# Adding an attention output bias on GpSimd instead of by a matmul, and moving a rotated sum to another buffer

### What does this kernel compute?

```python
x = x + attention_0(layernorm(x), ctx)   # 16 heads of 16
x = x + cos_sin_ffn(layernorm(x))
x = x + attention_1(layernorm(x), ctx)
x = x + quantised_ffn(x)

def attention(x, ctx):
    q, k, v = split(x @ Wq + bq), split(ctx @ Wk + bk), split(ctx @ Wv + bv)
    q, k = rotary(q), rotary(k)          # layer 1: q * cos + rotate_half(q) * sin
    y = softmax(q @ k.T / 4) @ v
    return merge(y) @ Wo + bo
```

### Which lines change?

The bias matmul and its two operands go. A new GpSimd operation, xb, adds the bias to the batch's rows of `x_res` in place, after the layer norm has read them and long before xa adds the projection. In layer 1 the sum rb3 is written to `kqr` instead of `kq`; hh and hl read it there. So qe and ke, which write `kq`, wait for the sum instead of for the low part, and the rotation transfer, which writes `kqr`, waits for the low part instead of for the sum. The other slots, the banks and the order of the work are as before; `BANK`, `HELD` and `DRAIN` are written in a longer form that gives the same banks and the same waits.

```diff
+    PLACE[0]: "xb": (2, 9)      PLACE[1]: "xb": (0, 8)
...
+    turned = kqr if rope else kq
...
                     for n in due("rot", i, k):
                         sp.wait_ge(sem["act_k"], n + 1)
                         sp.wait_ge(sem["act_q"], n + 1)
-                        after(sp, sem["sum"], n - lo)
+                        after(sp, sem["pool_low"], n)
...
+                for n in due("xb", i, k):
+                    pool.wait_ge(sem["bo"], 1)
+                    pool.wait_ge(sem["pool_xn"], n + 1)
+                    xr = x_res[:, 2 * (n - lo):2 * (n - lo) + 2, :]
+                    pool.tensor_tensor(xr, xr, bo[:, :].unsqueeze(1).to_broadcast([P, NT, D]), ALU.add).then_inc(sem["pool_b"], 1)
...
-                        pool.tensor_tensor(kq[:, :, :, :], kq[:, :, :, :], kqr[:, :, :, :], ALU.add).then_inc(sem["sum"], 1)
+                        pool.tensor_tensor(turned, kq[:, :, :, :], kqr[:, :, :, :], ALU.add).then_inc(sem["sum"], 1)
                 for n in due("hl", i, k):
                     pool.wait_ge(sem["high_kq"], n + 1)
-                    pool.tensor_tensor(KQ_LOW, kq[:, :, :, :], KQ_HIGH.bitcast(F32), ALU.subtract).then_inc(sem["pool_low"], 1)
+                    pool.tensor_tensor(KQ_LOW, turned, KQ_HIGH.bitcast(F32), ALU.subtract).then_inc(sem["pool_low"], 1)
...
         def project_rows(x, t, act):
-            if x == "o":
-                pe.matmul(bank[x][:, t, :], pick[:, :], bohl[:, :], start=True, stop=False)
...
                     for n in due(f"{x}e", i, k):
                         act.wait_ge(sem[f"pe_{x}"], n + 1)
-                        after(act, sem["pool_low"], n)
+                        after(act, sem["pool_low"], lo if rope else n)
+                        if rope:
+                            after(act, sem["sum"], n - lo)
...
-                        act.activation(KQ_HIGH, kq[:, :, :, :], ACT.Copy).then_inc(sem["high_kq"], 1)
+                        act.activation(KQ_HIGH, turned, ACT.Copy).then_inc(sem["high_kq"], 1)
...
                 for n in due("xa", i, k):
                     dve.wait_ge(sem["pe_o"], n + 1)
+                    dve.wait_ge(sem["pool_b"], n + 1)
```

More of the change, by code:

```diff
@@ L72 @@
 PLACE = (
[15 rows of a table removed]
[11 rows of a table added]
      "xa": (-3, 9), "bn": (-3, 15), "ag": (-3, 15), "ex": (-3, 13)},
 )
+PAIR = (
+    (0, 1, 2, 3, 4, 5, 6, 7, 8, 9, 10, 11, 12, 13, 14, 15),
+    (0, 1, 2, 3, 4, 5, 6, 7, 8, 9, 10, 11, 12, 13, 14, 15),
+)
 BANK = (
-    {"xT": 0, "q": 0, "k": 0, "v": 2, "mT0": 2, "mT1": 2, "o": 1},
-    {"xT": 0, "q": 1, "k": 2, "v": 1, "mT0": 1, "mT1": 2, "o": 0},
[6 rows of a table added]
 )
 HELD = (
[6 rows of a table removed]
[50 rows of a table added]
 )
@@ L149, in __init__ @@
         self.bo = sb("bo", [P, D])
-        self.bohl = sb("bohl", [P, D], F32R)
-        self.pick = sb("pick", [P, P], F32R)
         self.bst = sb("bst", [P, 16, 6])
@@ L161, in __init__ @@
         self.misc = [ps(f"misc{j}", [P, KT, S]) for j in range(3)]
+        self.banks = [t[:, j, :, :] for t in (self.s_bank, self.t_bank) for j in range(2)] + [t[:, :, :] for t in (self.eo, *self.misc)]
 def attention(core, layer, sem, f_sem, tiles, w, x_res, stats, extent, consts, src, scratch):
@@ L180, in attention @@
     negm, mhi, mT, less_high, den, rden = tiles.negm, tiles.mhi, tiles.mT, tiles.less_high, tiles.den, tiles.rden
-    bqk, bvc, bo, bohl, pick, bst, mvt = tiles.bqk, tiles.bvc, tiles.bo, tiles.bohl, tiles.pick, tiles.bst, tiles.mvt
+    bqk, bvc, bo, bst, mvt = tiles.bqk, tiles.bvc, tiles.bo, tiles.bst, tiles.mvt
     kq, kqr, cs = tiles.kq, tiles.kqr, tiles.cs
@@ L191, in attention @@
     nmr, rstd = stats[:, :, 0], stats[:, :, 1]
[L192 to L195, removed]
+    misc, bank = tiles.misc, {n: tiles.banks[j] for n, j in BANK[layer].items()}
+    turned = kqr if rope else kq
     ident, eps = consts["ident"], consts["eps"]
@@ L200, in attention @@
     sem = dict(sem, **core.sems(f"L{layer}", "b_load w_load rstd ones_set bvx ones0 pe_bo bo whl_q whl_k whl_v whl_o"
-                                + (" rot prod sum" if rope else " lora lora_w less v_set eo_set pick high_c"
+                                + (" rot prod sum" if rope else " lora lora_w less v_set eo_set high_c"
                                    " x_load0 x_load1 x_load2 x_load3 x_load4 ident")))
@@ L215, in attention @@
     weights = 16 * 4 * (1 if rope else 3)
-    lora_banks = (misc[0], misc[1], s_bank[0], s_bank[1])
+    lora_banks = (misc[0], misc[1], tiles.banks[0], tiles.banks[1])
     LOADED = (0, 8, 22, 36, 50, TILES)
@@ L228, in sync_begin @@
             sp.wait_ge(sem["c_store"], 16 * lo)
+            sp.wait_ge(sem["pool_b"], lo)
         else:
@@ L340, in gpsimd_begin @@
             ins.then_inc(sem["v_set"], 1)
[L341 to L345, removed]
         else:
             pool.wait_ge(sem["pe_o"], lo)
-        pool.memset(bohl[:, :].bitcast(F32), 0.0).then_inc(sem["bo"], 1)
         pool.wait_ge(sem["b_load"], biases)
@@ L431, in tensor_begin @@
             pe.wait_ge(sem["ident"], 16)
-            pe.wait_ge(sem["pick"], 3)
             pe.wait_ge(sem["lora_w"], 4)
@@ L437, in tensor_begin @@
         mm.then_inc(sem["pe_bo"], 1)
-        pe.wait_ge(sem["bo"], 4)
+        pe.wait_ge(sem["bo"], 1)
         for n in "qkvo":
@@ L449, in read_out @@
                     of = n - back
-                    if other == "xT":
+                    if other[1:].isdigit():
+                        j = int(other[1:])
+                        pe.wait_ge(*{"s": (sem["dve_s"], 16 * of + j + 1), "t": (sem["act_p"], 16 * of + j + 1),
+                                     "p": (sem["act_eo"], 2 * of + j + 1)}[other[0]])
+                    elif other == "xT":
                         pe.wait_ge(sem["dve_xT"], of + 1)
@@ L465, in project_rows @@
         def project_rows(x, t, act):
-            if x == "o":
-                pe.matmul(bank[x][:, t, :], pick[:, :], bohl[:, :], start=True, stop=False)
             for j, (k, cw, ca) in enumerate((k, cw, ca) for cw, ca in TERMS for k in range(KT)):
-                mm = pe.matmul(bank[x][:, t, :], act[:, ca, k, P * t:P * (t + 1)], whl[x][:, cw, k, :], start=j == 0 and x != "o", stop=j == 5)
+                mm = pe.matmul(bank[x][:, t, :], act[:, ca, k, P * t:P * (t + 1)], whl[x][:, cw, k, :], start=j == 0, stop=j == 5)
             return mm
@@ L476, in scores @@
                 pe.wait_ge(sem[f"stack{h}"], 96 * (n + 1))
-            if rope and n == lo and k == 0:
-                pe.wait_ge(f_sem["act_sq"], B)
-            after(pe, sem["dve_s"], 16 * n + k - 1)
+            read_out(f"s{k}", n)
             rows = slice(64 * u, 64 * u + ROWS)
             for t in range(KT):
-                mm = pe.matmul(s_bank[k % 2][:, t, :], qst[n % 2][rows, j, t, P * qt:P * (qt + 1)], kst[n % 2][rows, j, t, :],
+                mm = pe.matmul(bank[f"s{k}"][:, t, :], qst[n % 2][rows, j, t, P * qt:P * (qt + 1)], kst[n % 2][rows, j, t, :],
                                start=True, stop=True)
@@ L492, in scores_T @@
                 pe.wait_ge(sem["ones0"], 64)
-                if rope:
-                    pe.wait_ge(f_sem["dve_xT"], B)
             if k % 8 == 0:
                 pe.wait_ge(sem[f"m_load{h}"], 16 * (n + 1))
-            after(pe, sem["act_p"], 16 * n + k - 1)
+            read_out(f"t{k}", n)
             rows = slice(64 * u, 64 * u + ROWS + 2)
             for t in range(KT):
-                mm = pe.matmul(t_bank[k % 2][:, t, :], kst[n % 2][rows, j, t, P * kt:P * (kt + 1)], qst[n % 2][rows, j, t, :],
+                mm = pe.matmul(bank[f"t{k}"][:, t, :], kst[n % 2][rows, j, t, P * kt:P * (kt + 1)], qst[n % 2][rows, j, t, :],
                                start=True, stop=True)
@@ L507, in step @@
             for k in range(16):
[L508 to L512, removed]
+                for j in (j for j, slot in enumerate(PAIR[layer]) if slot == k):
+                    first = scores(i + 1, j) if on(i + 1) else iter(())
+                    second = scores_T(i, j) if on(i) else iter(())
+                    for _ in range(KT):
+                        next(first, None)
+                        next(second, None)
                 for h in range(2):
@@ L561, in step @@
                                 pe.wait_ge(sem["act_v"], n + 1)
-                                after(pe, sem["act_eo"], 2 * n + h)
+                                read_out(f"p{h}", n)
                                 if n == 0 and h == 0:
@@ L567, in step @@
                                     head = HT * t + HJ * h + j
-                                    mm = pe.matmul(eo[SLOT * j:SLOT * j + VS, t, :], vext[n % 3][:, kt, VS * head:VS * (head + 1)],
+                                    mm = pe.matmul(bank[f"p{h}"][SLOT * j:SLOT * j + VS, t, :], vext[n % 3][:, kt, VS * head:VS * (head + 1)],
                                                    prob[h][:, kt, j, t, :], start=kt == 0, stop=kt == NT - 1)
@@ L591, in step @@
```

(34 more changed lines are left out.)

### What did one profiled run look like?

The page is one execution under the profiler, slowest core; times in us unless marked ns, Lnnn a source line. Parts: engine busy times, 40 slices in busy tenths (PEclk is TensorE's granted clock), DMA queues, the critical chain, the costliest instruction groups (busy, mean ns, idle before and its releaser), DMA issues.

```text
span 1866.7 us, 38162 instructions
## 1 busy us (share of the span) xinstructions
PE 1632.4 (87%) x13992; PEld 1240.0 (66%) x13992; DVE 1326.5 (71%) x2572; ACT 1202.9 (64%) x2131; POOL 885.0 (47%) x734
## 2 busy tenths in 40 slices
PE   5699999999999889868988988898889968996987
PEld 4567777777777567746666666666666547775977
DVE  5667777777777868745666666677666757876976
ACT  1267777767777668726666666676666636777875
POOL 3245555555555230235655666656666326532432
PEclk9699999999999989968999999999999778998999
DMA  8456666667677410055666766666666514553775
GB/s 251 90 138 160 157 160 152 168 155 159 159 153 161 110 60 1 23 115 123 150 141 145 148 145 139 138 151 150 143 147 144 121 50 169 217 245 125 257 251 181
DMA packets 151338, 273.02 MB, mean 146 GB/s; under 512 B 39776, under 2 KB 66016, under 8 KB 143968
## 3 DMA queue, kind: packets, MB, share of 16 engines
q1 hardware_dynamic: 151152, 270.57, 57.7%
HBM read 85.80 MB, written 55.57 MB: 76 GB/s over the span
## 4 chain that ended last, share of the span: by engine, by line
PE 44%; POOL 14%; DMA 13%; DVE 12%; issue 6%; SPq 6%; ACT 5%; POOLq 0%; DVEq 0%; ACTq 0%
PE L_misc L462 9%; PE L_s_bank L482 9%; PE L_eo L568 7%; DMA L_kqq<-L_kqq 7%; POOL L_kqq L364 6%; PE L_misc L469 6%; DVE L_negm L692 4%; DMA L_prob<-hidden_scratch 3%; SPq L260 3%; POOL L_kqq L408 3%; PE L_t_bank L500 2%; POOL L_cT L394 2%; PE L_t_bank L1128 2%; PE L_s_bank L838 2%; POOL L_hl L411 2%
## 5 line engine op out<-in xcount | busy, mean ns | idle before, releaser
L692 DVE TENSOR_REDUCE L_negm<-L_s_bank 128x2 f32<-128x512 f32 x1024 | 661.7, 682 | 365.2 <-PE L_s_bank L482 364.5
L592 ACT ACTIVATE L_prob<-L_t_bank 128x512 f32<-128x512 f32 x1024 | 573.9, 597 | 314.4 <-PE L_t_bank L500 305.3
L482 PE MATMUL L_s_bank<-L_kst,L_qst 48*128 48x256 f32 x2048 | 442.3, 327 | 61.5 <-DVE L_negm L692 45.7
L500 PE MATMUL L_t_bank<-L_qst,L_kst 50*128 50x256 f32 x2048 | 435.1, 325 | 25.0 <-ACT L_prob L592 20.1
L482 PEld LDWEIGHTS L_s_bank<-L_kst,L_qst 48*128 48x128 f32 x2048 | 302.1, 195 | 216.4 <-DVE L_negm L692 118.9
L500 PEld LDWEIGHTS L_t_bank<-L_qst,L_kst 50*128 50x128 f32 x2048 | 299.4, 195 | 39.5 <-ACT L_prob L592 28.5
L568 PE MATMUL L_eo<-L_prob,L_vext 128*17 128x256 f32 x4096 | 270.6, 395 | 3.4 <-ACT L_prob L592 3.3
L364 POOL TENSOR_TENSOR L_kqq<-L_kqq,L_z 128x1024 f32<-128x1024 f32 x64 | 151.0, 2381 | 164.1 <-DMA L_kqq<-L_kqq 164.1
L411 POOL TENSOR_TENSOR L_hl<-L_kqq,L_hl 128x1024 fp32r<-128x1024 f32 x64 | 152.1, 2377 | 62.3 <-ACT L_hl L624 59.5
L568 PEld LDWEIGHTS L_eo<-L_prob,L_vext 128*17 128x17 f32 x4096 | 102.8, 99 | 99.8 <-issue 13.3
L612 ACT ACTIVATE L_kqq<-L_misc,L_bqk 128x256 f32<-128x256 f32 x256 | 107.4, 474 | 73.1 <-PE L_misc L462 52.1
(11 more groups left out here) (200 smaller groups left out, 2753.7 us busy)
## 6 DMA issues: line engine op xcount, KB each, us to landing
L_kst<-L_hl SPq DMA_DIRECT2D x384, 128.0 KB, 3.4
L_qst<-L_hl SPq DMA_DIRECT2D x384, 128.0 KB, 4.1
hidden_scratch<-L_prob SPq DMA_DIRECT2D x28, 1024.0 KB, 3.8
L_prob<-hidden_scratch SPq DMA_DIRECT2D x18, 1024.0 KB, 6.3
c_scratch<-L_cT SPq DMA_DIRECT2D x32, 512.0 KB, 4.9
L_z<-r_scratch SPq DMA_DIRECT2D x64, 256.0 KB
L_cT<-c_scratch SPq DMA_DIRECT2D x32, 512.0 KB, 3.6
L_kqq<-L_kqq SPq DMA_DIRECT2D x64, 256.0 KB, 4.4
```

The costliest lines, as they stand in the source:

```text
L482: mm = pe.matmul(s_bank[k % 2][:, t, :], qst[n % 2][rows, j, t, P * qt:P * (qt + 1)], kst[n % 2][rows, j, t, :], start=True, stop=True)
L500: mm = pe.matmul(t_bank[k % 2][:, t, :], kst[n % 2][rows, j, t, P * kt:P * (kt + 1)], qst[n % 2][rows, j, t, :], start=True, stop=True)
L592: act.activation(prob[h][:, kt, j, :, :], t_bank[k % 2][:, :, :], ACT.Exp, scale=HD ** -0.5).then_inc(sem["act_p"], 1)
L692: dve.tensor_reduce(negm[:, h, 0, :].rearrange("p (j t q) -> p j t q", j=HJ, t=KT)[:, j, :, qt], s_bank[k % 2][:, :, :], AX.X, ALU.max, ne ...
```

### How fast was the old version?

| what | value |
| --- | --- |
| time, median of 3 (lowest to highest) | 1873.82 us (1870.23 to 1876.03) |
| the profiled execution's span | 1866.7 us |
| busy: TensorE, VectorE, ScalarE, GpSimd | 1632.4, 1326.5, 1202.9, 885.0 us |
| chain that ended last, by engine | TensorE 44%, GpSimd 14%, DMA 13%, VectorE 12%, issue 6%, transfer issues of SyncE 6%, ScalarE 5% |
| 100 to 600 us (layer 0): TensorE busy, GpSimd busy, granted clock | 483.85 us, 260.56 us, 1.00 |
| 1000 to 1460 us (layer 1): TensorE busy, GpSimd busy, granted clock | 409.25 us, 280.95 us, 0.94 |

### Faster or slower?

Run time went down by 0.66%.

| | before | after |
| --- | --- | --- |
| time, median of 7 each, side by side | 1871.44 us (1865.37 to 1876.03) | 1860.38 us (1854.59 to 1865.52) |
| ratio, 95% interval | | 0.9934 (0.9914 to 0.9955) |
| span of the profiled execution | 1866.7 us | 1852.8 us |
| busy: TensorE, GpSimd | 1632.4, 885.0 us | 1620.2, 963.8 us |

The account below looks back on a forecast made before the run. TensorE was taken to pace layer 0, and a loop through the rotation transfer and GpSimd about half of layer 1. Layer 0 matmuls 7, layer 1 matmuls 3 and buffer 3 made 13 us off 1873.8: 1861 us, range 1847 to 1872.

Parts of the forecast that it names:

- The bias matmuls in layer 0: TensorE's chain in layer 0: two bias matmuls fewer per batch save 0.22 us a batch, 7 us over 32 batches.
- The matmuls in layer 1: Layer 1, paced about half by another loop: 3 us of the 7 us of bias matmuls were counted.
- The second buffer: Layer 1: frees ScalarE from waiting for the low part, 0.45 us a batch, 14 us in 32; 3 us counted.
- The part on the rotation transfer: Layer 1: its new wait for the low part changes nothing, since issue order already puts it behind stack transfers waiting for that.
- The addition on GpSimd: 1.28 us each, swallowed by GpSimd's waits: between cl and hh in layer 0, before yl in layer 1.
- The feared 41 us: Layer 1: the wait before yl moves along, each addition delays a rotation step 1.28 us; about 1908 us; slower: chance 0.10.

### Why was the prediction right?

**The main cause of the measured gain.** The gain of 11 to 12 us comes from taking the bias off TensorE: with the bias moved and the sum left in the old buffer the kernel took 1859.72 us against 1869.3 us of the kernel before, ratio 0.9956 (0.9935 to 0.9977), and with the buffer changed alone 1870.12 us, ratio 1.0014 (0.9994 to 1.0033). Two parts of it can be seen in the traces. In layer 0, which TensorE paces, a batch takes 17.80 us instead of 17.91 us in every profile without the bias matmuls, about 3 us over the 26 batch periods that show it; with matmuls of zeros put in their place the period was 17.91 us again. Between the layers the set-up of the bias for its matmul left VectorE: the two additions to x around it stood 5.80, 5.87 and 6.26 us apart in three profiles with the set-up and 4.73 to 4.74 us in five without, 1.1 to 1.5 us less. That whole stage took 171.1 to 172.5 us with the set-up and 168.2 to 170.8 us without, 2.9 us less in the mean, but its other gaps vary by 1 us and more between executions. The rest, more than half, isn't traced to a cause: 3.5 us of the profiled difference lie in layer 1, and 3 us in the end of that layer and the last block, a stretch that varied by 4 us between two profiles of the kernel before (372.1 and 375.6 us).

**The bias matmuls in layer 0: right mechanism, half the size.** The prediction took 0.22 us a batch, 7 us in all. The stream did lose that: from the last score matmul before the projection to the first after it, start to start, 1.25 us became 1.13 us and 1.23 us became 1.12 us, 0.24 us a batch. But the period fell by 0.115 us, so half was given back within the batch. Over 25 batches the two stretches of score matmuls after the first projection became 0.05 and 0.08 us longer, which is all that this projection had saved; those after the second changed by +0.08 and -0.07 us, so its saving stayed. The first is lost to VectorE, at least in the second of its two stretches: a score matmul there starts 0.05 us after a row maximum has ended, before and after alike, and TensorE, which comes earlier now, waits for it. TensorE being busy for 97% of a stretch did not mean that each of its instructions was worth its full length.

**The matmuls in layer 1: the step does not hold as a price.** The prediction counted 3 us for fewer matmuls there. Layer 1 gained 3.5 us in the profiles, which looks like it. But with 256 extra matmuls of zeros in that layer the kernel was no slower, ratio to the kernel before 0.9942 (0.9919 to 0.9965) against 0.9934 without them, and in the profiled execution the layer was 9.7 us shorter, 672.1 us, with the granted clock at 0.95 instead of 0.91. What the layer takes can't be priced by TensorE's instruction count alone. Whether the 3.5 us are more than the variation between executions (682.9 to 686.0 us in three profiles with the bias matmul) stays open.

**The second buffer: 3 us counted, nothing measured.** With the buffer changed alone the kernel took 1870.12 us against 1869.3 us, ratio 1.0014 (0.9994 to 1.0033). The failed step is the reading of 9.8 us of ScalarE's idle time as a price of the wait for the low part. Before qe writes q's half of `kq` it waits for q's projection too, and in the kernel before that ended only 0.11 to 0.14 us before the start of qe even where the low part came last; with the wait gone the idle time was 22.9 us against 22.8 us. (9.8 us over 21 batches is 0.47 us each and 15 us in 32, where the prediction has 0.45 and 14; that changes nothing here.) The part on the rotation transfer was right: its new wait cost nothing, as the order of issue already held it behind the same low part.

**The addition on GpSimd: right.** It takes 1.29 us, 0.01 us off the estimate from an equal tile. In layer 1 the wait before yl shrank by 22.6 us for 28.3 us of additions, in layer 0 the wait before hh by 35 us for 36.1 us. Without any addition the kernel took 1858.25 us against 1860.38 us, with ratios to the kernel before of 0.9940 and 0.9934. The feared 41 us, for a wait before yl that moves along with yl, did not come: most of the addition went into that wait.

**What was not in the sum.** The bias's set-up on VectorE in the block between the layers, worth 1.1 to 1.5 us, was overlooked. It, and what layer 1 and the end gained without a settled cause, stand where the prediction had 4 us more in layer 0 and 3 us for the buffer. The total of 13 us was met with two of its three terms wrong in size, and the third unsettled: the way and the rough size were foreseen, the closeness of the sum is luck.

### What carries over to other kernels?

When an idle group names its releaser, look at when the other things that instruction needs were ready: here a wait that ended 0.1 us after another was worth 0.1 us at most, and not the 9.8 us of idle time that were put down to it. A small operation can go to a slower engine for nothing where it is placed just ahead of an instruction of that engine that already waits, as the addition was ahead of yl and hh; compare that wait before and after. And look at what holds TensorE's next bank before pricing a shorter stream: at a granted clock of 1.00, 0.24 us less in the stream gave 0.115 us a batch, since VectorE's row maxima held the scores after one of the two projections.

### What did the runs show of the hardware?

- More matmuls in a stage where TensorE waits often went with a higher clock and cost the kernel no time that can be measured: with 256 matmuls of zeros added to layer 1, most of them 0.12 us in the stream, or 0.22 us behind a switch, the granted clock of the whole kernel was 0.928 to 0.948 in ten executions instead of 0.921 to 0.935 in seven (means 0.938 and 0.926), and the ratio to the kernel before 0.9942 instead of 0.9934. In the profiled executions layer 1 took 672.1 us instead of 681.8 us, with 64.8 us instead of 122.9 us at the lower of the two levels.
- The first matmul with a full 128-row operand after score matmuls pays for the switch, whichever it is: six projection matmuls took 0.71 us behind a bias matmul and 0.91 us without it.
- Stages of one kernel vary by more than the effect under study: layer 1 of the kernel before took 685.3 and 682.9 us in two profiles, while layer 0's batch period, at a granted clock of 1.00, agreed to 0.01 us (17.91 and 17.92 us).
